# Filtered resampling and attention on eight images: half of the images in quarters from load to up-sampling, and one output product for both halves of the weighted sums

### What was edited?

1. **Quarters.** Images 0 and 1 and images 2 and 3 become two quarters; images 4 to 7 stay together in loading and on POOL. The window DMAs are 6 + 6 of 128 KB and 6 of 256 KB, in this order. DVE adds the bias twelve times on 256 columns. An up-sampling step n now makes two chunks for one quarter: two products of 256 columns into the two halves of a PSUM bank. `leaky` still reads 512 columns. `GN1_BATCHES` is (0,2), (2,4), (4,8), so images 0 and 1 share the first coefficients.
2. **Merge.** POOL's `merge(i)` multiplies each half of `sums` with a column of ones and zeros that keeps the rows of its heads, and adds the two. DVE's `normalise` multiplies the 256 merged columns with the inverse denominators; `project_out` and `turn_bias` are one product each instead of two, with one `wo_s` for all heads.
3. **Orders.** The lists of PE, ACT, DVE, POOL and SP are new. On POOL `split_w1` comes after the bias adds and `first_coefficients(0)`, and `normalise(1)` comes directly after these; the merges stand between later steps. On SP `rows(4)` goes ahead of `stack(6)`, and `store(0)` behind `stack(7)` and `rows(6)`.

```diff
-GN1_BATCHES = [(0, 1), (1, 4), (4, 8)]
+GN1_BATCHES = [(0, 2), (2, 4), (4, 8)]
...
-            for half in range(2):
+            for q, n in ((0, 1), (1, 1), (2, 2)):
                 for t in range(NWIN):
                     r0 = WINDOW_ROWS[t] * W
-                    sp.dma_start(win_at(t, half), xw[r0:r0 + 128, half * BH:(half + 1) * BH]).then_inc(win_in[t][half], 16)
+                    sp.dma_start(win_at(t, q, n), xw[r0:r0 + 128, q * Q:(q + n) * Q]).then_inc(win_in[t][q], 16)
...
             stack(5)
+            rows(4)
             stack(6)
-            rows(4)
             rows(5)
-            store(0)
             stack(7)
             rows(6)
+            store(0)
...
+            def merge(i):
+
+                pool.wait_ge(sums_ready, i + 1)
+                if i:
+                    pool.wait_ge(weighted_ready, i)
+                pool.tensor_scalar(masked[:, 0, :], sums[:, 0, :], half_rows[0], 0.0, ALU.mult, ALU.add).then_inc(masked_made, 1)
+                pool.tensor_scalar(masked[:, 1, :], sums[:, 1, :], half_rows[1], 0.0, ALU.mult, ALU.add).then_inc(masked_made, 1)
+                pool.wait_ge(masked_made, 2 * (i + 1))
+                pool.tensor_tensor(merged[:, :], masked[:, 0, :], masked[:, 1, :], ALU.add).then_inc(merged_ready, 1)
...
             split_wqk()
             add_bias(3)
-            split_w1()
             first_coefficients(0)
+            normalise(1)
             add_bias(4)
             add_bias(5)
+            split_w1()
             first_coefficients(1)
-            for j in range(1, 4):
+            normalise(2)
+            normalise(3)
+            first_coefficients(2)
+            normalise(4)
+            merge(0)
+            for j in range(5, 8):
                 normalise(j)
...
+            merge(1)
             second_coefficients(3)
             second_norm(0)
+            merge(2)
             second_norm(1)
+            merge(3)
             second_coefficients(4)
             second_norm(2)
             second_norm(3)
+            merge(4)
+            merge(5)
             second_coefficients(5)
             second_norm(4)
+            merge(6)
             second_norm(5)
             second_coefficients(6)
             second_norm(6)
+            merge(7)
             second_coefficients(7)
...
-                pe.matmul(up_bank[n % 4], up_w[:, UP_WEIGHT_OF[m], :, :].rearrange("p a b -> p (a b)"),
-                          win_at(WINDOW_OF[m], half), start=True, stop=True).then_inc(up_done, 1)
+                for j in range(2):
+                    m = 2 * k + j
...
+                    mm = pe.matmul(up_bank[n % 4][:, j * Q:(j + 1) * Q], up_w[:, UP_WEIGHT_OF[m], :, :].rearrange("p a b -> p (a b)"),
+                                   win_at(t, q), start=True, stop=True)
+                mm.then_inc(up_done, 1)
...
-                for half in range(2):
-                    mm = pe.matmul(po[:, 0, 0:N], wo_s[:, half, :], weighted[:, half, :], start=(half == 0), stop=(half == 1))
-                mm.then_inc(proj_done, 1)
+                pe.matmul(po[:, 0, 0:N], wo_s[:, :], weighted[:, :], start=True, stop=True).then_inc(proj_done, 1)
...
-                dve.tensor_tensor(weighted[:, :, :], po[:, 0, None, 0:N].to_broadcast([128, 2, N]), sums[:, :, :],
-                                  ALU.mult).then_inc(weighted_ready, 1)
+                dve.wait_ge(merged_ready, i + 1)
+                dve.tensor_tensor(weighted[:, :], po[:, 0, 0:N], merged[:, :], ALU.mult).then_inc(weighted_ready, 1)
```

More of the change, by code:

```diff
@@ L56 @@
 NWIN = len(WINDOW_ROWS)
-DVE_WINDOWS = [(t, 0) for t in range(NWIN)]
-POOL_WINDOWS = [(t, 1) for t in range(NWIN)]
+QUARTERS = 4
+Q = B // QUARTERS * C
 TOP = 127
@@ L206, in build @@
         wmlp_in = sem("wmlp_in")
-        win_in = [[sem(f"win_in{t}{h}") for h in range(2)] for t in range(NWIN)]
+        win_in = [[sem(f"win_in{t}{q}") for q in range(3)] for t in range(NWIN)]
         kron_ready = sem("kron_ready")
@@ L655, in _ @@
+            read_rows(7)
+            spread_inverse(5)
             exponentials(6, 2)
-            squash(6)
+            squash(5)
             exponentials(6, 3)
             exponentials(6, 4)
-            read_rows(7)
-            for j in range(5, 8):
-                exponentials(6, j)
+            read_proj(5)
+            exponentials(6, 5)
+            squash(6)
+            exponentials(6, 6)
+            exponentials(6, 7)
             squash(7)
+            exponentials(7, 0)
+            exponentials(7, 1)
@@ L676, in _ @@
             spread_inverse(7)
-            squash(11)
             read_proj(7)
-            for j in range(12, 16):
+            for j in range(11, 16):
                 squash(j)
@@ L908, in _ @@
                 pe.matmul(px[:, 0, 0:N], y[:, 0, 0:128], y[:, 0, :], start=True, stop=True)
-            for j in range(0, 8):
+            for j in range(0, 5):
                 upsample(j)
@@ L1078, in _ @@
             maxima(4, 2, 1)
-            scores(2, 6, 0)
-            scores(2, 6, 1)
             group_means(3)
-            scores(2, 7, 0)
-            scores(2, 7, 1)
+            project_qk(6)
+            maxima(4, 3, 0)
+            maxima(4, 3, 1)
+            scores(3, 0, 0)
+            scores(3, 0, 1)
+            maxima(4, 4, 0)
+            maxima(4, 4, 1)
+            scores(3, 1, 0)
+            scores(3, 1, 1)
             weigh(2, 0, 0)
@@ L1106, in _ @@
             scores(3, 3, 1)
-            up_project(0, 0, 0)
-            project_out(2)
+            turn_sums(2)
+            maxima(4, 7, 0)
+            project_v(6)
             scores(3, 4, 0)
             scores(3, 4, 1)
-            maxima(4, 7, 0)
+            scores(3, 5, 0)
+            scores(3, 5, 1)
             maxima(4, 7, 1)
@@ L1538, in _ @@
                 reduce_max(1, j)
-            reduce_max(2, 0)
-            reduce_max(2, 1)
-            low_parts(4)
-            reduce_max(2, 2)
-            reduce_max(2, 3)
-            invert(0)
-            reduce_max(2, 4)
-            read_v(4)
-            reduce_max(2, 5)
-            reduce_max(2, 6)
-            normalise(0)
-            reduce_max(2, 7)
-            low_parts(5)
+            variance(2)
+            for j in range(0, 5):
+                reduce_max(2, j)
+            invert(0)
+            for j in range(5, 8):
+                reduce_max(2, j)
+            normalise(0)
+            low_parts(4)
             reduce_max(3, 0)
@@ L1574, in _ @@
-            reduce_max(4, 4)
-            normalise(2)
+            read_v(4)
+            reduce_max(3, 3)
+            invert(1)
+            reduce_max(3, 4)
+            reduce_max(3, 5)
+            normalise(1)
+            reduce_max(3, 6)
+            reduce_max(3, 7)
+            low_parts(5)
+            statistics(1)
+            reduce_max(4, 0)
+            means(3)
+            read_v(5)
+            reduce_max(4, 1)
+            reduce_max(4, 2)
+            read_means(3)
+            reduce_max(4, 3)
@@ L1605, in _ @@
-            reduce_max(6, 3)
-            reduce_max(6, 4)
-            invert(4)
-            reduce_max(6, 5)
-            normalise(4)
+            invert(3)
+            reduce_max(5, 7)
+            normalise(3)
+            reduce_max(6, 0)
+            swish_value(1)
+            reduce_max(6, 1)
+            statistics(3)
+            reduce_max(6, 2)
+            means(4)
+            reduce_max(6, 3)
+            read_means(4)
+            reduce_max(6, 4)
+            reduce_max(6, 5)
```

733 lines of the change are left out of this document (354 added, 379 removed).

### What did one profiled run look like?

The page is one execution under the profiler, slowest core; times in us unless marked ns, Lnnn a source line. Parts: engine busy times, 40 slices in busy tenths (PEclk is TensorE's granted clock), DMA queues, the critical chain, the costliest instruction groups (busy, mean ns, idle before and its releaser), DMA issues.

```text
span 154.0 us, 3146 instructions
## 1 busy us (share of the span) xinstructions
PE 145.3 (94%) x1126; PEld 121.1 (79%) x1126; DVE 90.2 (59%) x191; ACT 92.7 (60%) x189; POOL 55.1 (36%) x110
## 2 busy tenths in 40 slices
PE   6969994999998999999999999999999999999993
PEld 5426784589987789788897889797999799699891
DVE  1760107308479689799477978789596343344441
ACT  6999952755465788478575358186439564923130
POOL 6008996484005924001850003820002830801700
PEclk9999999999999999999999999999999999999999
DMA  3899200344370061430522501430001100000000
GB/s 104 221 378 368 99 4 0 81 123 105 105 184 22 4 173 37 109 98 2 144 65 74 136 0 40 117 92 2 4 2 35 35 4 34 0 34 4 34 34 34
DMA packets 11503, 12.11 MB, mean 79 GB/s; under 512 B 1632, under 2 KB 9696, under 8 KB 11488
## 3 DMA queue, kind: packets, MB, share of 16 engines
q1 hardware_dynamic: 11344, 11.87, 26.6%
q10 hardware_dynamic: 144, 0.04, 0.1%
HBM read 4.50 MB, written 1.05 MB: 36 GB/s over the span
## 4 chain that ended last, share of the span: by engine, by line
PE 75%; SPq 8%; DMA 5%; DVE 4%; POOL 3%; issue 3%; POOLq 0%
PE ps L796 11%; PE pm L770 10%; PE po L821 9%; PE px L901 8%; PE po L846 5%; SPq L276 4%; DMA wqk_s<-in_wqk 4%; PE pf L686 3%; PE pf L687 3%; PE pf L688 3%; SPq L296 3%; PE px L752 2%; PE pf L730 2%; PE po L730 2%; PE po L833 2%
## 5 line engine op out<-in xcount | busy, mean ns | idle before, releaser
L1459 DVE TENSOR_REDUCE neg_max<-pm 128x2 f32<-128x512 f32 x64 | 41.9, 681 | 12.6 <-PE pm L770 12.4
L488 ACT ACTIVATE up_t<-ps 128x512 f32<-128x512 f32 x64 | 35.8, 599 | 12.2 <-PE ps L796 11.5
L796 PE MATMUL ps<-q_stack,k_stack 128*128 128x256 f32 x128 | 27.6, 310 | 0.5 <-DMA q_stack<-max_row 0.5
L770 PE MATMUL pm<-k_stack,q_stack 127*128 127x256 f32 x128 | 25.6, 300 | 0.5 <-DVE neg_max L1459 0.4
L796 PEld LDWEIGHTS ps<-q_stack,k_stack 128*128 128x128 f32 x128 | 19.6, 190 | 3.2 <-issue 1.2
L372 POOL TENSOR_TENSOR sq<-gs 128x2 f32<-128x2 f32 (+1 forms) x5 | 1.0, 193 | 57.9 <-DVE gs L1417 57.9
L770 PEld LDWEIGHTS pm<-k_stack,q_stack 127*128 127x128 f32 x128 | 18.6, 189 | 2.2 <-issue 0.8
L901 PE MATMUL px<-win,w_s 128*128 128x256 f32 x56 | 15.7, 384 | 0.0
L821 PE MATMUL po<-up_t,v_aug 128*32 128x256 f32 x256 | 15.7, 382 | 0.0
L686 PE MATMUL pf<-xm_hi,w_hi 128*128 128x256 f32 x44 | 13.3, 302 | 0.0
L688 PE MATMUL pf<-xm_hi,w_lo 128*128 128x256 f32 x44 | 12.4, 281 | 0.0
(11 more groups left out here) (133 smaller groups left out, 298.9 us busy)
## 6 DMA issues: line engine op xcount, KB each, us to landing
win<-in_xw SPq DMA_DIRECT2D x12, 256.0 KB, 7.0
q_stack<-qk_parts SPq DMA_DIRECT2D x24, 128.0 KB, 2.5
k_stack<-qk_parts SPq DMA_DIRECT2D x24, 128.0 KB, 2.5
out<-win SPq DMA_DIRECT2D x8, 128.0 KB, 1.7
w_s<-in_w SPq DMA_DIRECT2D x1, 512.0 KB, 5.5
w_s<-in_w SPq DMA_DIRECT2D x1, 256.0 KB, 6.4
wqk_s<-in_wqk SPq DMA_DIRECT2D x1, 128.0 KB, 5.9
wo_s<-in_wo SPq DMA_DIRECT2D x1, 128.0 KB, 5.5
```

The costliest lines, as they stand in the source:

```text
L488: act.activation(probs[:, h // HALF, h % HALF, :, :].rearrange("p c n -> p (c n)"), ps[:, h % 2, :], ACT.Exp, scale=D ** -0.5).then_inc(pr ...
L770: return pe.matmul(pm[:, h % 2, c * N:(c + 1) * N], stack_rows(q_stack, i, slice(0, TOP))[:, h, c * 128:(c + 1) * 128], stack_rows(k_stack ...
L796: return pe.matmul(ps[:, h % 2, c * N:(c + 1) * N], stack_rows(k_stack, i, slice(0, TOP + 1))[:, h, c * 128:(c + 1) * 128], stack_rows(q_s ...
L1459: dve.tensor_reduce(neg_max[:, i % 2, 2 * h:2 * h + 2], pm[:, h % 2, :].rearrange("p (c n) -> p c n", c=2), AX.X, ALU.max, negate=True).th ...
```

### What were the times without the change?

| | us |
|---|---|
| median of 3 runs | 157.38 (157.21 to 157.85) |
| the profiled execution | 155.82 |
| its span, first to last instruction | 154.0 |
| PE busy (matmul) | 145.3 (94%), 1126 records |
| PE weight loads | 121.1 (79%) |
| DVE busy | 90.2 (59%) |
| ACT busy | 92.7 (60%) |
| POOL busy | 55.1 (36%) |

### Faster or slower?

Faster: a run takes 4.7% less time than it did.

The changed kernel takes 149.89 us, median of 4 runs (149.68 to 150.31); the kernel before took 157.30 beside it, median of 4 (157.20 to 157.85). The ratio is 0.9526, with a 95% interval from 0.9493 to 0.9558: 7.4 us faster. The profiled execution took 149.68 us, 6.1 less than that of before. Ratios leave out the runs that lie more than 1.5% above the fastest of the same kernel, so that a ratio need not be the quotient of two medians.

A forecast was written before the change was run, and what follows sets the result against it. PE was taken as the bound, fed too slowly in the opening, then never stopping. -3.7 - 0.5 - 1.2 + 0.4 = -5.0 us took the profiled 155.82 to 150.8; with 1.56 added, 152.4, range 149.8 to 157.0.

The forecast's parts named there:

- Output product and turn_bias, -3.7: PE after the opening: 16 fewer output records save 3.44 us, two fewer of turn_bias 0.3, counted whole.
- Merge at no cost: POOL's three instructions per image, 1.91 us, fit under the denominators' 2.70 us detour; cost taken 0.
- wqk at 16.4, coefficients at 20.5: Opening: wqk lands at 16.4 us, between 15.5 and 18.1; POOL has coefficients of two images at 20.5.
- DVE's three, 2.2 us: Opening: DVE's three instructions for image 0's parts take 2.2 us, the middle of 1.3 and 3.2.
- First projection at 22.7, first scores at 45.5: PE's opening: first q/k projection near 22.7 us, bounds 20.9 and 25.4; first scores near 45.5.
- rows(4), -0.5: SP's queue: rows(4) ahead of stack(6) removes PE's 0.5 us wait for a row of maxima.
- New orders, +0.4: New orders of PE, ACT and DVE: between -1.0 and +4 us, taken as +0.4.
- against -1.2: Opening up to the first scores: 0.9 us won before the first projection, 1.2 us in all.
- The median of the runs, 157.38, lies 1.56 above the profiled one, which gives 152.4: Whole kernel: the 1.56 us from profiled execution to median is added to the forecast 150.8.
- the clock falls: Rival: PE, idle before the first projection, drops to 1.2 GHz for 4 us, losing 2 us: 154.4; chance 0.04.
- The 0.8 us that the prediction took for what a measurement can tell: Whole kernel: about 0.5%, 0.8 us, is what a measurement can tell from no change.
- better: Rival: opening wins 1.5 us more, new orders close 1.0 of the gaps instead of adding 0.4: 149.5; chance 0.14.

The follow-up runs named there:

- e2: Kernel before with only the merge on POOL and the single output product, all other orders old: 156.0 us, ratio 0.9994.
- e3: Kernel before with w1's split later and the merge, without quarters or the new orders of PE, ACT and DVE: 154.07 us, ratio 0.988.
- e6: Changed kernel with every merge computed twice on POOL, same result: 158.24 us, ratio 1.0161 to the kernel before.
- e1: Kernel before with POOL's split of w1 moved behind the first coefficients and the last two bias adds: 154.57 us, ratio 0.9901.
- e8: Changed kernel with SP's stack(6) ahead of rows(4) again: 156.06 us, ratio 1.0004 to the kernel before.
- e9: Kernel before with four unused matmuls added in PE's wait ahead of the first q/k projection: 156.11 us, ratio 0.9982.
- a0_same: Changed kernel, unchanged, run again: 150.54 us, ratio 0.9664 to the kernel before.
- b0: Kernel before, unchanged, run again: 155.69 us, ratio 1.0007.
- e10: Changed kernel with the first maxima of image 3 directly behind the output product of image 0 in PE's order: 149.25 us, ratio 0.9583 to the kernel before.
- e5: Changed kernel with w1's split ahead of the first coefficients again: 155.67 us, ratio 0.9838 to the kernel before.
- e4: Changed kernel without the merge, two output products per image, quarters and new orders kept: 154.68 us, ratio 0.9886 to the kernel before.

### Why was the prediction right, and where its sizes were off?

*Output product and turn_bias, -3.7: right.* 16 records, no idle before them; by the summed distances -3.6 and -0.3. But e2 and e3 show that the step "all of it lies in stretches where PE is never idle, so I count it whole" holds only with the new orders, which the prediction had valued at +0.4 by themselves. A PE that never idles does not make a product's whole time a gain: in the old orders 2.8 of 3.05 us came back, 1.1 of them at one late merge, the rest as shorter waits and longer distances.

*Merge at no cost: right.* Cover 2.70 us was expected against 1.91; a merge took 1.73 to 1.76 and PE never waited for it. The margin is smaller than 0.8 us in five images (0.19 at the least), and e6 and the late merge of e2 and e3 show the price beyond it.

*wqk at 16.4, coefficients at 20.5: right* (16.6 and 20.7). Neither bound alone set the time: wqk was issued 2.1 us later (11.61, before 9.54) and landed 1.1 later.

*DVE's three, 2.2 us: too long.* They took 1.51, near the lower bound of 1.3. Beside normalise(1) the second and third ended 0.15 and 0.26 us after the POOL instruction that ran as they started; in the earlier trace rows the first two ended 0.15 us each after POOL's 1.3 us bias adds, and in e1 the three ended 0.15, 0.15 and 0.27 us after theirs. So a DVE instruction looks held until its neighbour on POOL is done, and short neighbours hold it less. The Trainium skill's rule of the lock ("SBUF — State Buffer", "SBUF: two separate sides") is borne out in kind; the 2.0 us worked out from it were too long because it held all three, while the first began 0.06 us ahead of POOL's and took 0.41, unheld.

*First projection at 22.7, first scores at 45.5: right and a little better* (22.42 and 44.55). PE lacks nothing from 26.2 to 47.2 where half of 0.6 us had been left.

*rows(4), -0.5: right as a difference to before* (the wait is gone), but e8 shows that in the new orders the same place costs 5.5 us when undone, the clock's part included.

*New orders, +0.4.* One new wait did come, 1.2 us for k_stack, and scores with it are 1.7 us longer; around the reciprocals, the group means, the values and up-sampling PE's distances are 1.9 shorter. With the smaller differences, rows(4) among them, that makes some -0.6 where -0.5 and +0.4 had stood. With -3.9 for the products and -1.7 for down-sampling and the wait for xn_lo behind it (against -1.2) that is, but for rounding, the -6.1 measured between the profiles, where -5.0 was forecast.

*"The median of the runs, 157.38, lies 1.56 above the profiled one, which gives 152.4": the term that was most mis-sized.* It was carried over as if it belonged to the way of measuring. It belonged to the wait of 2.2 us for xn_lo: behind it the clock falls in part of the executions (a mean of 0.989 in 31 of the 74 runs of before in the experiments, in five of ten of e2), and work in the gap removes that (e9). The change shortens the wait to 0.6 us, so the offset went too: 0.2 in the changed kernel. 1.1 us of the sum and 1.35 of this term are the 2.5 us between 152.4 and 149.89. The rival "the clock falls" had the mechanism but looked for it in the new kernel, with the earlier trace rows as evidence against it; it was in the old one, in executions that the profile did not show. Its 4 us at the half clock and 2 us of work, for which it named no row, are near e2's 3.4 and 1.7.

Against before's runs at the full clock the change is worth 5.2 us on the chip where a0_same ran (155.72 to 150.54) and 5.7 to 6.0 by its first runs; the rest of the 7.4 is, going by the times of its four runs, before's lower clock. The 0.8 us that the prediction took for what a measurement can tell was too little for this kernel, whose own median lay between 155.69 (b0) and 157.38.

So 149.89 lies below the forecast's own 151 to 154, inside the whole range (from 149.8) by 0.09 us, which is luck, and beside the rival "better", whose reasons came true in part only: the opening won 0.5 of the 1.5 us more, the orders 0.5 of the 1.4.

*What stays open.* Which of the new orders (PE's, ACT's, DVE's) lets the saved work through was not taken apart, nor the quarters separated from them. How much of the 0.5 to 0.7 us in the old orders is due to the one late merge was not tried either. Why the clock falls in some executions only, no run here settles.

### What carries over to other kernels?

Work taken off a full engine is a gain only if the operands of what follows come earlier as well: price it together with the order in which the engine asks for them, and try it in the old order, since the two are not a sum (0.7 and 0.9 us apart, over 5 together). When the timed runs lie above the profiled one, ask which wait of the profile could be worse in other executions before that offset is added to a forecast. A wait such as these 2.2 us on TensorE is worth shortening even where the profile shows the full clock behind it.

### What did the runs show of the hardware that was not expected?

The same wait is followed by the full clock in one execution and by the half clock in another: 2.2 us of waiting in before's profile and 2.0 in b0's left 1.00, 2.1 us in e2 was followed by 3.4 us at 0.50. In the profiles with waits of 2.4 (e10), 4.0 (e8) and 4.4 us (e5) the clock fell; where the longest was 1.2 (e1, e9, e3), 1.5 (the changed kernel) or 1.7 us (e4) it stayed within 0.2% of full speed.

The landing of the first windows is not steady: with the same 18 DMAs the window for which DVE waits longest in the opening could be worked on at 9.49 us in the changed kernel's profile, at 9.79 in a0_same's and at 10.13 in e10's and e4's. PE's waits for windows came to 1.5, 1.9 (in two places), 2.4 and 1.7 us.
